# Layer norms without a Newton step, and a router's exponentials as powers on GpSimd

### Which function is being tuned?

```python
def _layernorm(x, axis=-1, eps=1e-05):
    m = jnp.mean(x, axis=axis, keepdims=True)
    v = jnp.var(x, axis=axis, keepdims=True)
    return (x - m) / jnp.sqrt(v + eps)

# second router, inside _L1_ffn_ref
    gate = jax.nn.softmax(flat_x @ w_gate.T, axis=-1)
    topk_scores, topk_idx = jax.lax.top_k(gate, TOP_K)
    cw = (jax.nn.one_hot(topk_idx, N_EXPERTS, dtype=flat_x.dtype) * topk_scores[..., None]).sum(axis=1)
    h = jax.nn.gelu(jnp.einsum('td,edh->teh', flat_x, W1) + b1, approximate=False)

    x = x + jnp.tanh(g_xattn[0]) * _L0_xattn_ref(_layernorm(x, axis=-1), ...)
    x = x + jnp.tanh(g_ffn[0]) * _L0_ffn_ref(_layernorm(x, axis=-1), ...)
    x = x + jnp.tanh(g_xattn[1]) * _L1_xattn_ref(_layernorm(x, axis=-1), ...)
    x = x + jnp.tanh(g_ffn[1]) * _L1_ffn_ref(_layernorm(x, axis=-1), ...)
```

### What was edited?

The Newton step after GpSimd's power is gone, and `y` is scaled by the power itself. In the second router VectorE writes `lg - max` to `eg`, GpSimd raises e to it in place, and VectorE sums the eight results; before, ScalarE took the exponential with its sum.

```diff
+        base = sb("base", [PART, EXPERTS])
...
         def _(pool):
+            pool.memset(base[:, :], math.e)
             pool.memset(neghalf[:, :], -0.5).then_inc(half_set, 1)
...
+                elif kind == "exp_gate":
+                    r, = a
+                    pool.wait_ge(lg_shifted, r + 1)
+                    pool.tensor_tensor(eg[:, r, :], base[:, :], eg[:, r, :], ALU.pow).then_inc(eg_ready, 1)
...
-                elif kind == "exp_gate":
-                    r, = a
-                    act.wait_ge(nmg_ready, r + 1)
-                    act.activation(eg[:, r, :], lg[:, r, :], ACT.Exp, bias=nmg[:, r:r + 1],
-                                   accum_out=sumg[:, r:r + 1]).then_inc(eg_ready, 1)
...
-                    v.tensor_scalar(nmg[:, r:r + 1], m8[:, r, 0:1], -1.0, None, ALU.mult).then_inc(nmg_ready, 1)
+                    v.tensor_scalar(eg[:, r, :], lg[:, r, :], m8[:, r, 0:1], None, ALU.subtract).then_inc(lg_shifted, 1)
...
                     dve.wait_ge(eg_ready, r + 1)
+                    link(v.tensor_reduce(sumg[:, r:r + 1], eg[:, r, :], axis=AX.X, op=ALU.add))
                     link(v.reciprocal(rg[:, r:r + 1], sumg[:, r:r + 1]))
...
-                    each = [slice(r, r + 1) for r in tiles]
-                    link([v.scalar_tensor_tensor(nt1[:, t], rst[:, t], rst[:, t], vpe[:, t],
-                                                 op0=ALU.mult, op1=ALU.mult) for t in each][-1])
-                    link(v.tensor_scalar(nt2[:, span(tiles)], nt1[:, span(tiles)], -0.5, 1.5, ALU.mult, ALU.add))
-                    link(v.tensor_tensor(rr[:, span(tiles)], nt2[:, span(tiles)], rst[:, span(tiles)], ALU.mult))
                     for r in tiles:
-                        last = v.tensor_scalar(y[:, r, :], src[:, r, :], mv[:, r, 0:1], rr[:, r:r + 1],
+                        last = v.tensor_scalar(y[:, r, :], src[:, r, :], mv[:, r, 0:1], rst[:, r:r + 1],
                                                ALU.subtract, ALU.mult)
```

More of the change, by code:

```diff
@@ L1 @@
+import math
 import concourse.bass as bass
@@ L329, in flamingo @@
         mv = sb("mv", [PART, QT, 2])
-        vpe, rst, nt1, nt2, rr = (sb(n, [PART, QT]) for n in ("vpe", "rst", "nt1", "nt2", "rr"))
+        vpe, rst = (sb(n, [PART, QT]) for n in ("vpe", "rst"))
         lg, eg = sb("lg", [PART, QT, EXPERTS]), sb("eg", [PART, QT, EXPERTS])
@@ L334, in flamingo @@
         dm, tm, pr = sb("dm", [PART, QT]), sb("tm", [PART, QT]), sb("pr", [PART, QT, 2])
-        nmg, sumg, rg = (sb(n, [PART, QT]) for n in ("nmg", "sumg", "rg"))
+        base = sb("base", [PART, EXPERTS])
+        sumg, rg = (sb(n, [PART, QT]) for n in ("sumg", "rg"))
         oh = sb("oh", [PART, QT, 2, EXPERTS])
@@ L368, in flamingo @@
         dm_ready, tm_ready = sem("dm_ready"), sem("tm_ready")
-        nmg_ready, eg_ready = sem("nmg_ready"), sem("eg_ready")
+        lg_shifted, eg_ready = sem("lg_shifted"), sem("eg_ready")
         we_ready, x_final, tgate_ready = sem("we_ready"), sem("x_final"), sem("tgate_ready")
```

### What does the profiler show before the change?

How to read it: one execution, slowest core, us unless ns; L and a number is a source line. 1 busy time by engine, 2 the same in 40 slices (tenths; PEclk the granted TensorE clock), 3 DMA queues, 4 the chain that set the end, 5 groups by cost and what they waited for, 6 DMA issues and landing times.

```text
span 200.7 us, 5555 instructions; the slowest of 8 cores (195.1 to 200.7 us)
## 1 busy us (share of the span) xinstructions
PE 172.5 (86%) x2248; PEld 115.7 (58%) x2248; DVE 149.8 (75%) x387; ACT 117.9 (59%) x253; POOL 102.0 (51%) x86
## 2 busy tenths in 40 slices
PE   7479887999899999899919989794999869969994
PEld 4146462354445555455505478793767739959883
DVE  2355775789698989899993657889648689389795
ACT  2135344467578786767815996686237135866980
POOL 3200009999999995199997028264100010482270
PEclk9999998599999999999997999999669996999999
DMA  5912389849953442100000000000000000000000
GB/s 81 292 62 54 88 206 275 312 143 267 338 169 105 159 142 65 63 0 3 5 0 3 0 3 2 3 3 0 2 3 2 0 0 3 0 0 3 3 13 18
DMA packets 4985, 14.51 MB, mean 72 GB/s; under 512 B 1024, under 2 KB 2352, under 8 KB 4928
## 3 DMA queue, kind: packets, MB, share of 16 engines
q1 hardware_dynamic: 4816, 13.52, 22.2%
q0 software_dynamic: 144, 0.64, 1.2%
HBM read 12.40 MB, written 0.13 MB: 62 GB/s over the span
## 4 chain that ended last, share of the span: by engine, by line
PE 58%; DVE 18%; issue 9%; ACT 6%; POOL 5%; DMA 3%; SPq 0%; POOLq 0%; DVEq 0%; ACTq 0%
PE pO L730 12%; PE pA L685 9%; PE pB L716 7%; PE pB L758 5%; POOL probs L487 5%; DVE mxp L951 4%; PE pA L776 3%; PE pA L635 3%; PE pA L800 3%; PE pO L819 3%; PE pB L651 3%; DMA ctxT<-in_ctxT 3%; DVE probs L998 2%; DVE y L911 2%; ACT probs L556 2%
## 5 line engine op out<-in xcount | busy, mean ns | idle before, releaser
L951 DVE TENSOR_REDUCE mxp<-pA 128x1 f32<-128x512 f32 x96 | 60.4, 683 | 11.2 <-PE pA L685 10.8
L556 ACT ACTIVATE probs<-pB 128x1024 f32<-128x1024 f32 (+1 forms) x56 | 53.4, 961 | 22.8 <-PE pB L716 22.4
L487 POOL TENSOR_SCALAR probs<-staging 128x512 f16<-128x512 f32 x33 | 24.7, 751 | 46.8 <-ACT staging L565 40.7
L565 ACT ACTIVATE staging<-pB,rest 128x128 f32<-128x128 f32 x132 | 36.2, 398 | 19.1 <-PE pB L758 19.0
L730 PE MATMUL pO<-probs,vst 128*9 128x128 f32 (+1 forms) x832 | 34.8, 284 | 0.7 <-ACT probs L556 0.4
L776 PE MATMUL pA<-w2hi,probs 128*128 128x128 f16 (+1 forms) x264 | 27.6, 220 | 2.4 <-DVE probs L998 1.6
L685 PE MATMUL pA<-kst,qst 64*128 64x512 f16 x96 | 25.3, 401 | 1.5 <-DVE mxp L951 1.5
L730 PEld LDWEIGHTS pO<-probs,vst 128*9 128x9 f32 (+1 forms) x832 | 17.5, 91 | 15.0 <-issue 9.3
L998 DVE SCALAR_TENSOR_TENSOR probs<-staging,probs 128x512 f16<-128x512 f32 x33 | 23.7, 720 | 3.2 <-POOL probs L487 3.0
L758 PE MATMUL pB<-y16hi,w1hi 128*128 128x128 f16 x132 | 24.4, 223 | 0.8 <-ACT staging L565 0.8
L758 PE MATMUL pB<-y16hi,w1lo 128*128 128x128 f16 x132 | 24.5, 223 | 0.0
(11 more groups left out here) (163 smaller groups left out, 278.1 us busy)
## 6 DMA issues: line engine op xcount, KB each, us to landing
staging<-in_w_split SPq DMA_DIRECT2D x9, 768.0 KB, 7.7
sc<-in_side SPq DMA_DIRECT2D x2, 800.5 KB, 8.6
ctxT<-in_ctxT SPq DMA_DIRECT2D x3, 256.0 KB, 6.2
kst<-khi SPq DMA_DIRECT2D x6, 100.1 KB, 7.9
staging<-in_w_split SPq DMA_DIRECT2D x1, 528.0 KB, 11.1
staging<-in_w_split SPq DMA_DIRECT2D x1, 516.0 KB, 3.4
staging<-in_w_split SPq DMA_DIRECT2D x1, 512.0 KB, 3.6
rest<-in_rest POOLq DMA_DIRECT2D x1, 429.5 KB, 7.1
```

The source lines that it names most:

```text
L487: pool.tensor_scalar(hid16[k][0], hid[k], HID_SCALE[l], 0.0, ALU.mult, ALU.add).then_inc(hid_hi, 1)
L556: act.activation(halves[0], halves[1], ACT.Exp, scale=HD ** -0.5).then_inc(b_done, 1)
L565: last = act.activation(hid[(n - 1) % HIDS][:, cols], bank[:, cols], ACT.Silu if l == 0 else ACT.Gelu, scale=UNSCALE, bias=rb1[:, c:c + 1] ...
L951: v.reduce_max(mxp[i % 2][:, h, c:c + 1], bank[:, 0:CHUNKS[c][1]], axis=AX.X).then_inc(a_done, 1)
```

### How long did it take before?

| | |
|---|---|
| time, median of 3 | 201.2 us (200.91 to 202.43) |
| profiled execution | 202.52 us |
| its span, slowest core | 200.7 us (cores 195.1 to 200.7) |
| PE busy | 172.5 us, 86% |
| DVE busy | 149.8 us, 75% |
| ACT busy | 117.9 us, 59% |
| POOL busy | 102.0 us, 51% |
| chain that ended last | PE 58%, DVE 18%, issue 9%, ACT 6%, POOL 5%, DMA 3% |

### What did the forecast say?

Bound by a VectorE-GpSimd-TensorE chain around the norms, and in the last 30 us by TensorE and ScalarE's Gelus alternating. Norms 2.6 + table loads 1.1 + earlier tail 0.2 = 3.9 us, 201.2 to 197.3 us, range 195.2 to 199.9.

### Faster or slower?

Change in run time: -4.4%.

| | before | changed |
|---|---|---|
| time, median of 4 | 201.06 us (200.29 to 202.43) | 192.64 us (191.65 to 192.75) |
| ratio | | 0.956, 95% interval 0.951 to 0.961 |
| span, slowest core | 200.7 us | 189.9 us |
| DVE busy | 149.8 us | 146.5 us |
| PE busy | 172.5 us | 167.7 us |

The change takes 8.4 us off, over twice what was forecast. The page of the kernel after: busy time by engine, the granted clock in 40 slices, and the chain that ended last.

What follows compares the result with a forecast made beforehand.

Steps and rivals of the forecast that it cites:

- The norm inside the first attention: First attention's layer norm: its share of the Newton saving was said to hide mostly behind other work.
- Each norm was priced at 0.73 us: Seven layer norms: three dependent VectorE Newton operations removed from each, at medians of 0.22, 0.15 and 0.36 us.
- 2.6 us of at most 3.6 put on the path: Five norms on or near the chain of waits: 3.6 us at most, 2.6 us counted as saved.
- The two table loads: Second router's exponential among ScalarE's Gelus: two loads, 3.0 us without a Gelu, about 1.1 us coming back.
- TensorE's thin stretch from 190 to 195 us: After the Gelu gap: TensorE falls to 75 matmuls in 5 us, where 3.95 would do.
- The strongest way to the other side: Second router: slow eight-column GpSimd power delays hidden-tile halving twice, 2 to 3 us each; 203.5 us; over 1% slower: 0.03.

### Why was the prediction wrong?

The forecast was 197.3 us, with a range from 195.2 to 199.9; the kernel took 192.64 us. The direction was right, and the amount, 3.9 us for 8.4, was not.

**The main cause of the measured gain.** The Newton step cost much more than its operations, in two ways; the first is shown, the second in part. First, in the norm that runs inside the first attention, VectorE's operations waited for GpSimd's weight split: nt 1.05 us, rr 1.33 us and y 3.21 us, where without GpSimd beside them they take 0.21, 0.16 and 0.35. Putting the step back in this one norm of seven cost 3.9 us (196.58 us). Cutting GpSimd's last two splits to 8 columns, which leaves the other columns of those weights unmade and keeps every Newton step, took 196.61 us, 4.8 us less than the kernel before beside it. Second, behind a longer wait for y ahead of a transpose TensorE's granted clock was more often at half for microseconds. Putting the step back in the two norms of the second attention alone cost 6.0 us (198.64 us): 1.7 us of it is length, worked out from stretches on undisturbed cores (15.43 less 14.39, 14.15 less 13.51), and on four of eight cores 3.2 us is the clock. Over the ten kernels profiled the clock fell there on 25 of 48 cores behind a wait of 2.41 us and on none of 32 behind 1.36 to 1.38 us. But with the step put back in the two norms of the second experts (a wait of 1.94 us for 1.30) only three of eight cores fell, and the time was 194.74 us; what decides whether a core falls stays open.

**The norm inside the first attention was said to hide mostly behind other work.** This is the step that failed. Other work does not hide y there, since TensorE takes its steps in order: it stood at the transpose for 4.33 us until y was there, and ScalarE's exponentials then waited 5.57 us for TensorE. From the last maximum of the attention to the first router's logits the change took 3.6 us off (16.28 to 12.70), where the forecast had next to nothing. The warning was in the rows it used: the durations of nt and rr were given as minimum, median and maximum, 157, 216 and 1046 ns and 159, 358 and 1332 ns. The forecast took medians, and the maxima were all in this one norm.

**Each norm was priced at 0.73 us, and 2.6 us of at most 3.6 put on the path.** As a length this was near, a little low. On undisturbed cores the stretches that end in the second normalised tile of the second attention and in both of the second experts became shorter by 0.64, 0.63 and 0.69 us; the first norm of the second attention was worth 1.04 us, as its operations meet GpSimd's too (rr 0.57 us); the norm of tile 1 ahead of the first experts only 0.33 us net, behind expert work (this stretch and the next are 11.37 and 14.48 us in the kernel before, and 10.09 and 15.43 with the step out of this norm and in the next). That is 3.3 us. What was left out is that time without work for TensorE also costs clock.

**The clock.** The forecast had no term for it. In the kernel before, seven of eight cores took 13.9 to 14.1 us from the first to the second norm of the second experts, against 12.6 us on the least disturbed, and six took 22.0 us from there to the end, against 20.4; in the changed kernel seven of eight took 11.9, and all 20.3. With those two norms alone changed the lengths went to 11.9 and 20.6 on most cores, but the time only to 200.24 us; in the profiled execution one core still lost 3.2 us in the second attention, and ended last. Two gains that are small alone, 1.3 us with the norm inside the first attention changed alone and 1.2 us with these two, belong to an 8.4 us whole: time is that of the slowest of eight cores, and one core that falls elsewhere hides what the others save. The change also moved a fall: VectorE's router operations now meet GpSimd's last split, TensorE waits 2.5 us for them, and seven of eight cores lost 0.6 to 1.4 us behind it, against none with the step put back in the norm inside the first attention. The Trainium skill, "TensorE: Matmul & The Clock Gate", section "Part 1: The HAM clock gate", states that the array runs at half or full clock by how busy it has been; the rows agree in the two levels, 0.50 and 1.00 in whole stretches, and show both behind the same wait of 2.41 us.

**The two table loads were to cost 1.1 us of their 3.0.** That little of the 3.0 us is paid was right; the size depends on the clock. With ScalarE's exponentials put back alone in the changed kernel, where no core falls in the last stretch, that stretch became 0.29 us longer on every core (20.63 against 20.34). With all Newton steps kept, moving the exponentials made it 20.97 us on seven cores, against 21.96 on six before, so 1.0 us less; but the time was 201.24 us, ratio 0.9965, with 1 inside its interval. The forecast put all of TensorE's thin stretch from 190 to 195 us, 75 matmuls in 5 us, down to the loads; what thinned it was not tested.

**The strongest way to the other side was that GpSimd's power holds up the halving of hidden tiles.** It took 1.65 us for eight columns, and VectorE waited 0.77 us for the halving behind it. ScalarE's Gelus went on at their pace, and the last stretch was 0.29 us shorter with the power than with ScalarE's exponentials.

Worked out from the stretches: 3.6 us from the last maximum of the attention to the first router's logits (16.28 less 12.70), 3.3 us of length in the other norms, 0.1 us in the last stretch at full clock, and 2.2 us of clock (1.5 and 1.5 us less in the last two stretches on the median core, and 0.8 us more in the one to the second norm of the first experts), together 9.2 us; the median core's end moved by 9.5 us, from 196.16 to 186.68, of which 0.4 us lies ahead of the last maximum, and the measured time, that of the slowest core, by 8.4. Some of the 3.6 us is clock as well: in the kernel before the stretch from the end of y to the router's first operation took 3.54 us on most cores, at a clock of 0.50 behind the wait of 4.33 us, and 2.64 us with GpSimd's splits cut.

### What carries over to other kernels?

Where an operation's longest duration is several times its shortest, look up where the longest one stands and what GpSimd does beside it: compare the ends. Price a chain between two engines by the operation boundaries that it lets pass on the other engine, not by its own median lengths. And when TensorE waits for a small chain, count the clock it may lose afterwards, on the slowest core. Changes of that kind did not add up here: two parts taken out alone gave 1.3 and 1.2 us, and three parts put back alone cost 3.9, 6.0 and 2.1 us, of 8.4 in all. So try parts in both directions, and look at every core. And ask what an earlier operation will meet next: the step's wait is gone, and the router's silu now stands behind GpSimd instead.

### What did the runs show of the hardware?

A VectorE operation of 128 columns that reads and writes SBUF took 3.21 us beside one GpSimd operation of 3.09 us, and 0.35 us without; even one of a single column took 1.33 us for 0.16. Operations that read PSUM went on: in the changed kernel y16lo took 0.29 us in the middle of GpSimd's 1.47 us (start 100.82, within 99.68 to 101.15), and the maxima 0.68 us on average. GpSimd's power took 0.54 us for one column, 0.92 us at two of its places in each kernel, and 1.65 us for eight. And with the same wait of 2.41 us ahead of it the clock fell on some cores and stayed on others of the same run; what decides between them was not tested.
